# Another order of the same steps in a hand-interleaved attention stage with 16 heads

### What does this kernel compute?

```python
q = jnp.concatenate([qn, qr], -1)            # qr, and parts of the keys, are rotated (rope)
k1 = jnp.concatenate([kn, jnp.broadcast_to(kr, (B, N_HEAD, T, ROPE))], -1)
o1 = _attn(q, k1, v1, causal[None, None])
o2 = _attn(q, ks, vs)                        # 256 selected tokens
kw = jnp.concatenate([kw[..., :NOPE], _rope(kw[..., NOPE:], cos, sin)], -1)
winmask = causal & (ii[:, None] - ii[None, :] < WINDOW)   # WINDOW = 64
o3 = _attn(q, kw, vw, winmask[None, None])
o = g[:, 0] * o1 + g[:, 1] * o2 + g[:, 2] * o3
return o.transpose(0, 2, 1, 3).reshape(B, T, N_HEAD * VDIM) @ Wproj
```

### What does the change do?

Only the text of `ORDER` changes: the same steps, each once, in another order. The functions that issue them, and the waits that they work out from the order, are the same. Some moves: `v.v1.1` goes ahead of `near.4.0`; six `near` steps stand behind `score.5.0`; `load.next`, `load.own`, `ysum.1`, `sum.2` and most `far` steps come later; `ysum.3`, `sum.4` and `tr.q1` come earlier; `a.w3` and `a.q2` no longer stand between `near.3.3` and `score.0.0`; near the end `project.5`, three `v` steps and `a.q3` stand together.

```diff
@@ -1773,76 +1773,76 @@
 
 
 ORDER = """
-wk tr.q2 tr.q3 split.tr.q2 split.tr.q3
+wk tr.q2 split.tr.q2 tr.q3 split.tr.q3
 score.4.0
-score.4.1 v.v1.0 near.4.0
+score.4.1 v.v1.0 v.v1.1
 score.4.2
-score.4.3
-score.5.0 +load.next near.4.1 near.4.2 near.4.3
-score.5.1 near.5.0
+score.4.3 near.4.0 near.4.1
+score.5.0 near.4.2 near.4.3 near.5.0 value.4.4 near.5.1 near.5.2 near.5.3
+score.5.1 near.6.0
 score.5.2
-score.5.3 near.5.1 near.5.2 v.v1.1 near.5.3 near.6.0 value.4.4 near.6.1 near.6.2 near.6.3 turn.0.2 near.7.0 value.5.5 add.4 near.7.1 near.7.2 k1.0 near.7.3
-score.6.0 split.k1.0 k1.1 sum.1 norm.1 turn.0.3 k1.2 split.k1.1 split.k1.2
-score.6.1 k1.3 split.k1.3
-score.7.0
+score.5.3 near.6.1 near.6.2 near.6.3 turn.0.2 near.7.0 value.5.5 near.7.1 near.7.2 k1.0 near.7.3
+score.6.0 split.k1.0 add.4
+score.6.1 +load.next turn.0.3 sum.1 norm.1 value.6.6 k1.1
+score.7.0 k1.2 split.k1.1 split.k1.2 k1.3 split.k1.3
 score.7.1
-score.8.0 far.0.0 value.6.6 value.7.7 value.8.8 far.1.0 far.1.1
-score.9.0 far.2.0 far.2.1 far.2.2 turn.1.0 far.2.3
-score.9.1 far.3.0 far.3.1 ysum.1 far.3.2
-score.10.0 far.3.3
-score.11.0 far.4.0 far.4.1
-score.11.1
-score.11.2 far.4.2 far.4.3
-score.11.3 double.k0 far.4.4 far.5.0 +load.own far.5.1 value.9.9 value.10.10 value.11.11 add.5 far.5.2 add.6 far.5.3 add.7 add.8
-score.12.0 far.5.4 turn.1.1 far.5.5 join.4 far.6.0
-score.12.1 far.6.1
-score.12.2
-score.12.3 far.6.2 far.6.3
+score.8.0
+score.9.0 far.0.0
+score.9.1 far.1.0 far.1.1 far.2.0
+score.10.0 far.2.1 far.2.2 turn.1.0 far.2.3
+score.11.0 far.3.0 far.3.1 far.3.2 value.7.7 value.8.8 add.5 value.9.9 double.k0 value.10.10 far.3.3 far.4.0
+score.11.1 far.4.1 far.4.2
+score.11.2 far.4.3
+score.11.3 far.4.4 far.5.0 turn.1.1 add.6 add.7 add.8
...
-score.17.2 +a.q0 +split.tr.w0 +rot.q0
-score.17.3 +rope.w1
-score.18.0 ysum.3
-score.18.1 +tr.w1
-score.18.2
-score.18.3 +v.vw.0 +rope.q0 +tr.q0 sum.4 +split.tr.w1 norm.4 value.17.17 value.18.18 add.14 +split.tr.q0 +a.w2 +rot.w2 +a.q1
-score.19.0
-score.19.1 double.k1
+score.17.2 +a.q0
+score.17.3
+score.18.0 +rope.w1 +tr.w1 double.k1 sum.4 +rot.q0 +rope.q0
+score.18.1
+score.18.2 norm.4
+score.18.3 +tr.q0 value.17.17 value.18.18 +split.tr.w1 add.14 +split.tr.q0 +a.w2 +a.q1
+score.19.0 ysum.4 +rot.w2
+score.19.1
 score.19.2 +rot.q1 +near.0.0 +near.0.1
-score.19.3
+score.19.3 +near.0.2 +near.0.3 +rope.q1 +rope.w2 +double.w1
 score.20.0
-score.20.1 +near.0.2 +near.0.3 ysum.4
-score.20.2
-score.20.3 +near.1.0 +near.1.1
-score.21.0
+score.20.1
+score.20.2 +near.1.0
+score.20.3 +tr.w2 +tr.q1 +split.tr.w2 +double.w0 +split.tr.q1 value.19.19 value.20.20
+score.21.0 +near.1.1 +a.w3
 score.21.1
 score.21.2
-score.21.3 +near.1.2 +rope.w2 +tr.w2 +rope.q1 +double.w1 project.4 +double.s +tr.q1 +double.w0 +near.1.3 +split.tr.w2 +split.tr.q1 value.19.19 add.15 value.20.20 add.16 value.21.21
-score.22.0
-score.22.1
+score.21.3 add.15
+score.22.0 +rot.w3 add.16 +a.q2 +rot.q2 +near.1.2 +rope.w3
+score.22.1 +near.1.3
 score.22.2
-score.22.3 +near.2.0 +near.2.1
-score.23.0 +near.2.2 +near.2.3
-score.23.1 +double.w2 +near.3.0 add.17 +near.3.1 +turn.0.0
-score.24.0 +near.3.2 +near.3.3 +a.w3 +a.q2 +rot.q2
-+score.0.0 +turn.0.1 value.22.22 add.18 value.23.23 value.24.24 add.19 +rot.w3 add.20 sum.5 norm.5
-+score.0.1
-+score.1.0
+score.22.3 +near.2.0 +near.2.1 +near.2.2
+score.23.0 +turn.0.0 +near.2.3 +near.3.0 +near.3.1
+score.23.1
+score.24.0 value.21.21 value.22.22 add.17 +near.3.2 +near.3.3 add.18
++score.0.0
++score.0.1 +turn.0.1 +tr.w3 value.23.23 add.19 +double.s value.24.24 add.20 sum.5 +rope.q2 norm.5
++score.1.0 project.4
 +score.1.1
-+score.2.0
++score.2.0 ysum.5 +split.tr.w3
 +score.2.1
-+score.3.0 +rope.w3 +v.vw.1 +rope.q2 ysum.5 +v.vs.0 +tr.w3 +split.tr.w3 +a.q3 +rot.q3 +double.w3 project.5 +value.0.0 +value.1.1 +value.2.2 +add.0 +add.1 +value.3.3 +add.2 +add.3 +sum.0 +rope.q3 +norm.0
++score.3.0 project.5 +v.vw.0 +v.vw.1 +v.vs.0 +double.w3 +a.q3 +value.0.0 +value.1.1 +value.2.2 +add.0 +add.1 +double.w2 +value.3.3 +add.2 +add.3 +sum.0 +rot.q3 +rope.q3 +norm.0
 """
```

More of the change, by code:

```diff
@@ L1775 @@
 ORDER = """
-wk tr.q2 tr.q3 split.tr.q2 split.tr.q3
+wk tr.q2 split.tr.q2 tr.q3 split.tr.q3
 score.4.0
-score.4.1 v.v1.0 near.4.0
+score.4.1 v.v1.0 v.v1.1
 score.4.2
-score.4.3
-score.5.0 +load.next near.4.1 near.4.2 near.4.3
-score.5.1 near.5.0
+score.4.3 near.4.0 near.4.1
+score.5.0 near.4.2 near.4.3 near.5.0 value.4.4 near.5.1 near.5.2 near.5.3
+score.5.1 near.6.0
 score.5.2
-score.5.3 near.5.1 near.5.2 v.v1.1 near.5.3 near.6.0 value.4.4 near.6.1 near.6.2 near.6.3 turn.0.2 near.7.0 value.5.5 add.4 near.7.1 near.7.2 k1.0 near.7.3
-score.6.0 split.k1.0 k1.1 sum.1 norm.1 turn.0.3 k1.2 split.k1.1 split.k1.2
-score.6.1 k1.3 split.k1.3
-score.7.0
+score.5.3 near.6.1 near.6.2 near.6.3 turn.0.2 near.7.0 value.5.5 near.7.1 near.7.2 k1.0 near.7.3
+score.6.0 split.k1.0 add.4
+score.6.1 +load.next turn.0.3 sum.1 norm.1 value.6.6 k1.1
+score.7.0 k1.2 split.k1.1 split.k1.2 k1.3 split.k1.3
 score.7.1
-score.8.0 far.0.0 value.6.6 value.7.7 value.8.8 far.1.0 far.1.1
-score.9.0 far.2.0 far.2.1 far.2.2 turn.1.0 far.2.3
-score.9.1 far.3.0 far.3.1 ysum.1 far.3.2
-score.10.0 far.3.3
-score.11.0 far.4.0 far.4.1
-score.11.1
-score.11.2 far.4.2 far.4.3
-score.11.3 double.k0 far.4.4 far.5.0 +load.own far.5.1 value.9.9 value.10.10 value.11.11 add.5 far.5.2 add.6 far.5.3 add.7 add.8
-score.12.0 far.5.4 turn.1.1 far.5.5 join.4 far.6.0
-score.12.1 far.6.1
-score.12.2
-score.12.3 far.6.2 far.6.3
+score.8.0
[6 more added lines that the diff above has]
+score.11.3 far.4.4 far.5.0 turn.1.1 add.6 add.7 add.8
+score.12.0 far.5.1 ysum.1 far.5.2
+score.12.1
+score.12.2 far.5.3 far.5.4 join.4
+score.12.3 +load.own far.5.5 far.6.0
 score.13.0
[L1802 to L1805, removed]
+score.13.1 far.6.1
+score.13.2 far.6.2 far.6.3 far.6.4 sum.2 value.11.11 value.12.12 norm.2 join.5 add.9 sum.3 norm.3 +a.s +a.w0
+score.13.3
+score.14.0 +rot.s +rot.w0 far.6.5
 score.14.1
@@ L1808 @@
 score.14.3
-score.15.0 +rope.s far.7.2 far.7.3 turn.1.2
-score.15.1 far.7.4 far.7.5 far.7.6
-score.16.0 far.7.7 +tr.s +a.w1 join.7 +rope.w0 turn.1.3 +tr.w0 value.14.14 +rot.w1 value.15.15 value.16.16 +split.tr.s add.10 add.11 add.12 add.13
+score.15.0 ysum.3 far.6.6 far.6.7 join.6
+score.15.1 far.7.0 far.7.1 far.7.2
+score.16.0 +rope.w0 far.7.3 far.7.4 turn.1.2 far.7.5 +rope.s value.13.13 far.7.6 far.7.7 join.7 +tr.s +a.w1 +rot.w1 turn.1.3 +tr.w0 value.14.14 value.15.15 value.16.16 +split.tr.s +split.tr.w0 add.10 add.11 add.12 add.13
```

### Where does the old version spend its time?

The page is one execution under the profiler, slowest core; times in us unless marked ns, Lnnn a source line. Parts: engine busy times, 40 slices in busy tenths (PEclk is TensorE's granted clock), DMA queues, the critical chain, the costliest instruction groups (busy, mean ns, idle before and its releaser), DMA issues. The chain is left out here.

```text
span 2858.5 us, 51434 instructions
## 1 busy us (share of the span) xinstructions
PE 2406.1 (84%) x16365; PEld 1661.2 (58%) x16365; DVE 1885.7 (66%) x3656; ACT 1453.6 (51%) x2514; POOL 1325.8 (46%) x918
## 2 busy tenths in 40 slices
PE   5387896855699999999999999999999999995190
PEld 3265663544466666666666666666666666664070
DVE  2756763677487676776876867767768768674115
ACT  1124453332466666657666566576566665663030
POOL 0214563000155735636557466375474574661524
PEclk7597898866799999999999999999999999996595
DMA  2013120012312111121120111112111201111134
GB/s 109 1 26 69 45 46 9 1 45 72 63 43 53 23 42 41 38 50 34 42 53 15 49 42 36 50 34 44 50 34 42 53 15 50 40 39 41 60 105 64
DMA packets 83150, 126.10 MB, mean 44 GB/s; under 512 B 15296, under 2 KB 58816, under 8 KB 82928
## 3 DMA queue, kind: packets, MB, share of 16 engines
q1 hardware_dynamic: 72368, 110.46, 15.5%
q0 software_dynamic: 4816, 12.13, 2.1%
q10 hardware_dynamic: 5904, 2.71, 0.3%
HBM read 57.62 MB, written 16.00 MB: 26 GB/s over the span
## 5 line engine op out<-in xcount | busy, mean ns | idle before, releaser
L2397 ACT ACTIVATE a_PT<-PS 128x512 f32<-128x512 f32 (+1 forms) x1111 | 613.8, 585 | 352.5 <-PE PS L2269 244.7
L2127 POOL TENSOR_TENSOR a_KT<-a_PT 128x512 f32<-128x512 f32 (+2 forms) x179 | 418.2, 2351 | 472.6 <-ACT a_PT L2397 470.6
L2127 POOL TENSOR_TENSOR a_KT<-a_KT,a_PT 128x2048 f32<-128x2048 f32 (+3 forms) x128 | 391.6, 3059 | 8.8
L2466 DVE TENSOR_REDUCE a_NM<-PS 128x2 fp32r<-128x512 f32 x460 | 297.5, 687 | 125.6 <-PE PS L2219 122.3
L2268 PE MATMUL PS<-a_QH,a_KSW 128*128 128x256 f32 (+2 forms) x848 | 308.7, 383 | 6.7 <-ACT a_PT L2397 6.7
L2268 PE MATMUL PS<-a_QH,a_K 128*128 128x512 f32 (+3 forms) x768 | 307.2, 406 | 0.0
L2480 DVE TENSOR_REDUCE a_MX<-PS 128x1 f32<-128x512 f32 (+3 forms) x432 | 267.4, 665 | 39.2 <-PE PS L2230 21.2
L2269 PE MATMUL PS<-a_QL,a_K1B 76*128 76x512 f32 (+3 forms) x768 | 262.3, 348 | 0.0
L2230 PE MATMUL PS<-a_K,a_QH 128*128 128x512 f32 (+3 forms) x768 | 253.5, 398 | 0.0
L2216 PE MATMUL PS<-a_KSW,a_QH 128*128 128x512 f32 x460 | 199.1, 483 | 30.8 <-DVE a_QL L2450 30.7
L2115 POOL TENSOR_TENSOR a_TM<-a_R 128x128 f32<-128x128 f32 x306 | 131.7, 457 | 156.5 <-DVE a_R L2432 154.6
(11 more groups left out here) (426 smaller groups left out, 5433.4 us busy)
## 6 DMA issues: line engine op xcount, KB each, us to landing
a_KWB<-a_KSW SPq DMA_DIRECT2D x68, 256.0 KB, 3.3
a_K1B<-a_K SPq DMA_DIRECT2D x32, 512.0 KB, 5.3
a_XC<-latents SPq DMA_DIRECT2D x17, 512.0 KB, 3.6
a_CKS<-latents SPq DMA_DIRECT2D x17, 512.0 KB, 4.5
a_CF<-latents SPq DMA_DIRECT2D x17, 448.0 KB, 4.3
c_EX<-in_experts SPq DMA_DIRECT2D x1, 4608.0 KB, 16.9
a_KSW<-a_KSW SPq DMA_DIRECT2D x17, 256.0 KB, 4.1
a_QS<-a_HI SPq DMA_DIRECT2D x32, 128.0 KB, 2.4
```

Of the source, the lines that this page charges most:

```text
L2127: nc.gpsimd.tensor_tensor(total, one_in, other_in, ALU.add).then_inc(s["added"], 1)
L2397: nc.scalar.activation(PT[:, to:to + width], turning(key)[:, 0:width], ACT.Exp).then_inc(s["taken"], 1)
L2466: ins = nc.vector.tensor_reduce(out, bank.rearrange("p (a n) -> p a n", a=2), AX.X, ALU.max, negate=True)
```

### What were the times without the change?

| what | us |
|---|---|
| median of 3 runs | 2856.25 (2854.49 to 2860.19) |
| profiled execution, time | 2860.19 |
| profiled execution, span | 2858.5 |
| PE busy | 2406.1 (84%) |
| DVE busy | 1885.7 (66%) |
| ACT busy | 1453.6 (51%) |
| POOL busy | 1325.8 (46%) |
| 1160 to 1280: PE busy | 117.25 of 120 |
| 1160 to 1280: DVE, ACT, POOL busy | 87.36, 75.33, 67.84 |

### What was predicted before the run?

The prediction took TensorE to bound the stage that the change touches. Its terms, 12.6 + 3 + 5 - 3, gave about +17 us, or 2873 us; likeliest 2870 us, range 2836 to 2900 us.

### Faster or slower?

New time over old: 1.0135, so slower.

| what | before | after |
|---|---|---|
| median, us | 2858.22 (4 runs, 2854.49 to 2867.36) | 2898.86 (4 runs, 2893.95 to 2903.79) |
| ratio, 95% interval | | 1.0135 (1.0107 to 1.0163) |
| profiled execution, us | 2860.19 | 2886.79 |
| PE busy in the span, us | 2406.1 | 2420.8 |
| 15 passes of the stage, us | 1701.1 | 1724.5 |

The account below looks back on a forecast made before the run.

Parts of the forecast that it names:

- The new wait: At score.0.0, directly behind near.3.3 without a.w3 and a.q2: a wait like score.6.0's 0.79 us, adding 12.6 us over the passes.
- The wait at the start of the pass: PE's 1.97 us idle for split.tr.q2 was expected to stay, with v.v1.1 now waiting instead of near.4.0.
- The extra 0.3 us of near.4.0: At the start of each pass, near.4.0 would wait perhaps another 0.3 us for split.tr.q3, 5 us in all.
- The saving: In the stage, half of the 6.7 us of waits for exponentials might go, about 3 us.
- The small moves: Six near steps in a row behind score.5.0 and the dense pass end may add 0.2 us a pass, 3 us.
- The clock: Behind the wait at the pass start, the slow clock (0.50) was expected to stay: 5.8 us for about 2.9 us of work.
- The way to the other side: At the pass start, split.tr.q2 comes sooner; wait and slow clock return up to 78 us, about 2795 us; faster by over 0.2%: 0.28.

### Why the prediction had the direction right and the size too small

The main cause of the measured loss is the wait that `score.0.0` got when the projections `a.w3` and `a.q2` no longer stood between `near.3.3` and it: TensorE waits there in each of the 16 passes for VectorE's maxima, and the time from the first matmul of `near.3.3` to that of the next step went from 0.44 to 1.63 us. That one move alone, made in the kernel before, took it to a ratio of 1.0082 (1.0056 to 1.0108) of the 1.0135 (1.0107 to 1.0163) of the whole change. The prediction's terms came to +17 us (17.6 as they stand), its likeliest case was 2870 us, and the measured 2898.86 us lies only just inside its range, which ended at 2900 us; the change cost 39 us by the ratio.

- **The new wait was named and its size was a third too small.** The prediction took the 0.79 us of idle time ahead of `score.6.0`, which already stood behind `near.7.3` in the same way: 12.6 us in all. Start to start, `near.3.3` takes 1.19 us more, or 19 us in 16 passes. Two things were missed. The idle time of the profile is not all that a wait costs: `near.7.3` to `score.6.0` takes 1.41 us start to start, 0.97 more than the 0.44 us of `near.3.3` without a wait, while the profile shows 0.79 us idle. And VectorE was not free: `near.3.2` and `near.3.3` stand back to back, in the old order too, so VectorE still had two reductions to make (1.29 us) when TensorE ran out of work, where `near.7.3` has a `k1` step ahead of it; that is the reading of the other 0.22 us. With only `a.w3` and `a.q2` taken out of the gap of the kernel before, the time was the same 1.63 us. The Trainium skill says in TensorE: Matmul & The Clock Gate, section Architectural detail, that VectorE's queue is strictly first in, first out; the trace agrees, with the two reductions in a row from 1793.28 us on (1.29 us) and the matmul at 1794.62 us, behind the second.
- **The wait at the start of the pass stayed, as predicted, and for the reason given.** The prediction let `v.v1.1` take the PSUM bank of `tr.q2` and wait for the same split as `near.4.0` had. It waited 26.7 us in all; the 30.7 us of `near.4.0` hold one wait of 4.0 us in the first filling, so the passes had 26.7 us before too. The kernel before with the new start alone ran at 0.9996 (0.9980 to 1.0011).
- **The extra 0.3 us of near.4.0 did not come.** The prediction added 5 us for it. In the new order `score.4.2` and `score.4.3` stand ahead of `near.4.0` and cover the wait for `split.tr.q3`. How much hung on that was not seen: with `v.v1.1` moved alone and `near.4.0` right behind it, a second wait of up to 1.3 us came, the time at half clock rose from 30.7 to 95.6 us of 15 passes, and the kernel took 2907.97 us, ratio 1.0151.
- **The saving was too small by half.** The 6.7 us of waits for exponentials are gone altogether, where 3 us had been counted.
- **The small moves were undervalued.** The prediction gave 3 us to the bursts of `near` steps and the dense end of the pass; with its 5 us for `near.4.0` and its saving of 3, all that is not the new wait came to 5 us. At full clock all steps but `near.3.3` together are 0.54 us a pass longer, 8.6 us in all, the exponentials' waits taken off: one step is 0.54 us shorter, and some forty differ by 0.1 to 0.3 us, of both signs. The new start of the pass by itself added 0.14 us to a full-clock pass; the rest lies with moves that were not tried. A part can be that `value` and `sum` steps stand in 13 groups instead of 12: their matmuls use 32 columns of the array, and entering and leaving such groups took 8.5 us of a pass, start to start, instead of 8.2. That 0.3 us is the most it can be, since an ordinary start-to-start time of each kind fell away for it.
- **The clock was left out of the sum, and stays the uncertain part.** In the two profiled executions it cost the same. Over the runs the mean granted clock was 0.903 after and 0.905 before (the latter over the runs made beside the experiments), which would be about 6 of the 39 us, an estimate, but single runs of the kernel before spread from 0.898 to 0.909. 19 us for the wait, 9 for the small moves and 6 for the clock make 34 of 39 us; the rest is not settled.
- **The way to the other side was real but not taken by this change.** The prediction's strongest rival was that VectorE or ScalarE reaches the split of `tr.q2` sooner, so that the wait at the start of the pass shrinks and the slow clock behind it goes. With the transposes `tr.q2` and their split made in the pass before, the changed kernel lost 22.6 us of waits and nearly all of its time at half clock, and took 2868.51 us, about 30 us less. The prediction had put wait and clock together at 78 us, since it took the 1.97 us of one of the longest waits (most were 1.65 us) and let the clock fall in every pass; it fell in 6 of 15 before.

### What carries over to other kernels?

When an in-order engine meets a reduction's consumer right behind its producer, price the gap by start-to-start times of the same pattern and by how many reductions the other engine has still to make, not by the idle time shown. A filler may be moved only if something takes its place, and a filler put in shows the next wait: two `value` steps in the gap took all 17.7 us of the added wait away, and 9.2 us came back as a wait for POOL. When a move makes a new short wait, look at the granted clock as well as at the wait: the second wait at the start of the pass was worth 8 to 15 us, and the kernel with it lost 36.6 us in 15 passes; two steps put between the waits brought all of it back.

### What did the runs show of the hardware?

- The granted clock fell from 2.4 to 1.2 GHz around or behind the wait of 1.6 to 2.0 us at the start of a pass, of a PE that was otherwise busy nearly all of the time, but not behind each: in 6 of 15 passes before, 9 after, 2 of 15 with the new start in the old order. It fell in 14 of 15 where a second wait of up to 1.3 us followed; in the pass whose timeline is shown there it fell 0.4 us before that wait began, so the second wait is not shown to be the cause. With the wait at the start taken away it fell in 1 of 15, and that was the pass in which PE stood still once for 5.9 us. Behind the waits of 0.79 and 1.03 us for the maxima it fell in no pass of any of these kernels. The Trainium skill tells in TensorE: Matmul & The Clock Gate, section HAM oscillation, of a wait for a DMA of about 3 to 5 us in each iteration, behind which the slow clock is paid for every time; here shorter waits were enough, but only one kernel came near to every time (95.6 us at half clock in 15 passes).
- In that kernel, with `v.v1.1` moved alone, the product of time and mean granted clock was 2590 us, as in the kernel before: of a loss of 1.5% PE's waits in the stage show only some 8 us.
